# Causal attention with the two heads of a pair on two 64-row halves of TensorE

## What was changed

The key operand loses its zero half: each head of a pair now lies in its own 64 rows of both operands, and `scores` and `maxima` issue the pair as two matmuls of 58 and 54 rows that start at partitions 0 and 64 and write two banks. The mask's product, ident x late over 128 rows, becomes two products of 64 rows for each head. The 12 steps become 9, each with a full bank of 512 columns: narrow blocks share a bank, and ScalarE's exponential always reads 512 columns. VectorE still reduces each block by itself. The probabilities get three buffers of their own, so x stays in SBUF: `residual`, its stores and its loads go. The maxima are turned at step 2 through a bank of the maxima, no longer at step 5 through one of the values' banks. The memsets of the key and query operands go, and the load of a quad has 12 DMAs for 14.

```diff
-    k.residual = nc.dram_tensor("residual", [GROUPS, P, GT * E], F32).ap()
...
-                with sp.Fori(0, U) as u:
-                    wait_before(sp, n.added, u + 1)
-                    sp.dma_start(k.residual[bass.ds(u, 1)].rearrange("o p n -> p (o n)"),
-                                 x[:, bass.ds(GT * u, GT), :].rearrange("p t e -> p (t e)")).then_inc(s_kept, 16)
-                sp.wait_ge(s_kept, 16 * U)
...
-        prob = k.x[:, 2 * BT:, :].rearrange("p t e -> p (t e)").rearrange("p (a h n) -> p a h n", a=2, n=G)
+        PROBS = 3
+        prob = sb("d_prob", [P, PROBS, HEADS, G])
...
-        keys, queries = sb("d_keys", [P, QUADS, HEADS, S], F32R), sb("d_queries", [P, QUADS, QPAIRS, S], F32R)
-        ident_r, late = sb("d_ident_r", [P, P], F32R), sb("d_late", [P, P], F32R)
+        USED, BARE = TOP_ROW + 2, TOP_ROW
+        keys, queries = sb("d_keys", [P, QUADS, QPAIRS, S], F32R), sb("d_queries", [P, QUADS, QPAIRS, S], F32R)
+        ident_r, late = sb("d_ident_r", [P, SLOTS, P], F32R), sb("d_late", [P, SLOTS, P], F32R)
...
-        S_STEPS = [(qg, kt) for qg in range(2) for kt in range(GT * (qg + 1))]
-
-        M_STEPS = [(3, 0), (2, 0), (1, 0), (0, 0), (4, 0), (5, 0), (6, 0), (7, 0), (7, 1), (6, 1), (5, 1), (4, 1)]
+        S_TILES = [[(0, 0, 0, 0)], [(0, 1, 128, 0), (0, 3, 384, 384)], [(0, 2, 256, 0), (1, 6, 256, 256)],
+                   [(1, 0, 0, 0)], [(1, 1, 0, 0)], [(1, 2, 0, 0)], [(1, 3, 0, 0)], [(1, 4, 0, 0)],
+                   [(1, 5, 128, 0), (1, 7, 384, 384)]]
+
+        M_TILES = [[(3, 0, 4, 0)], [(0, 0, 1, 0), (2, 0, 3, 1)], [(1, 0, 2, 0), (5, 4, 2, 2)], [(4, 0, 4, 0)],
+                   [(5, 0, 4, 0)], [(6, 0, 4, 0)], [(7, 0, 4, 0)], [(7, 4, 4, 0)], [(4, 4, 1, 0), (6, 4, 3, 1)]]
...
-                    def scores(n, h):
...
-                        pe.matmul(banks[:, S_BANK + (HEADS * n + h) % BANKS, 0:G - at],
-                                  keys[:, quad, h, kt * P:(kt + 1) * P],
-                                  queries[:, quad, h // SLOTS, qg * G + at:(qg + 1) * G], start=True, stop=True)\
-                          .then_inc(s_s, 1)
+                    def scores(n, p):
+                        first = HEADS * n + SLOTS * p
+                        i = SCORES * u + first
+                        if not (isinstance(i, int) and i + SLOTS <= BANKS):
+                            pe.wait_ge(s_exp, i + SLOTS - BANKS)
+                        for part, (qg, kt, at, off) in enumerate(S_TILES[n]):
+                            for slot in range(SLOTS):
+                                rows = slice(ROWS * slot, ROWS * slot + USED)
+                                last = pe.matmul(banks[:, S_BANK + (first + slot) % BANKS, off:off + G - at],
+                                                 keys[rows, quad, p, kt * P:(kt + 1) * P],
+                                                 queries[rows, quad, p, qg * G + at:(qg + 1) * G], start=True,
+                                                 stop=True)
+                                if part == len(S_TILES[n]) - 1:
+                                    last.then_inc(s_s, 1)
+
+                    def maxima(n, p):
+                        first = HEADS * n + SLOTS * p
+                        if not (isinstance(mu, int) and mu == 0 and first + SLOTS <= BANKS):
+                            tile = first + SLOTS - BANKS
+                            pe.wait_ge(s_reduced, REDUCES * mu + reduced(tile) if tile >= 0
+                                       else REDUCES * (mu - 1) + reduced(tile + SCORES))
+                        outs = [banks[:, MAX_BANK + (first + slot) % BANKS, :] for slot in range(SLOTS)]
+                        cols = late_columns(n)
+                        for part, (t, chunk, width, off) in enumerate(M_TILES[n]):
+                            for slot in range(SLOTS):
+                                rows = slice(ROWS * slot, ROWS * slot + BARE)
+                                last = pe.matmul(outs[slot][:, off * P:(off + width) * P],
+                                                 queries[rows, mquad, p, t * P:(t + 1) * P],
+                                                 keys[rows, mquad, p, chunk * P:(chunk + width) * P], start=part == 0,
+                                                 stop=not cols and part == len(M_TILES[n]) - 1, skip_group_check=True)
+                                if part == len(M_TILES[n]) - 1 and not cols:
+                                    last.then_inc(s_m, 1)
+                        for c in range(SLOTS if cols else 0):
+                            for slot in range(SLOTS):
+                                rows = slice(ROWS * slot, ROWS * (slot + 1))
...
+                                last = pe.matmul(out, ident_r[rows, c, :], masked, start=False, stop=c == SLOTS - 1,
+                                                 skip_group_check=True)
+                                if c == SLOTS - 1:
+                                    last.then_inc(s_m, 1)
...
-                        for h in range(HEADS):
+                        for p in range(QPAIRS):
                             if unit is not None:
-                                scores(n, h)
+                                scores(n, p)
                             if ahead is not None:
-                                maxima(n, h)
+                                if n == 2 and p == 0 and turned is not None:
+                                    pe.wait_ge(s_top_rows, 4 * turned[0] + turned[1] + 1)
+                                maxima(n, p)
...
-                            act.activation(prob[:, n % 2, h, 0:G - at], banks[:, S_BANK + i % BANKS, 0:G - at], ACT.Exp)\
+                            act.activation(prob[:, n % PROBS, h, :], banks[:, S_BANK + i % BANKS, :], ACT.Exp)\
                                .then_inc(s_exp, 1)
...
-                                dve.tensor_reduce(out, banks[:, MAX_BANK + (HEADS * n + h) % BANKS, 0:width], AX_X, ALU.max, negate=True)\
-                                   .then_inc(s_reduced, 1)
+                                for t, chunk, width, off in M_TILES[n]:
+                                    out = top_late[:, order, t - GT:t - GT + 1] if chunk else top[:, order, t:t + 1]
+                                    dve.tensor_reduce(out, banks[:, MAX_BANK + (HEADS * n + h) % BANKS,
+                                                                 off * P:(off + width) * P], AX_X, ALU.max, negate=True)\
+                                       .then_inc(s_reduced, 1)
...
-                    pool.memset(keys[:].bitcast(F32), 0.0).then_inc(s_set, 1)
-                    pool.memset(queries[:].bitcast(F32), 0.0).then_inc(s_set, 1)
-                    pool.wait_ge(s_set, 2)
...
-                for g in range(1, GROUPS):
-                    sp.dma_start(*residual(g)).then_inc(s_x, 16)
```

More of the change, by code:

```diff
@@ L1499, in attention_causal, with diagonal, diagonals, reduced @@
         SCORES = HEADS * STEPS
-        LOADS = SLOTS * 7
+        REDUCES = HEADS * sum(len(tile) for tile in M_TILES)
+        LOADS = SLOTS * 6
         LAG = 2
[L1503 to L1508, removed]
+        def diagonal(n):
+            return [off for qg, kt, at, off in S_TILES[n] if kt >= GT * qg]
+        DIAG = sum(bool(diagonal(n)) for n in range(STEPS))
+        def diagonals(n):
+            return sum(bool(diagonal(m)) for m in range(n))
+        def reduced(tile):
+            n, h = divmod(tile, HEADS)
+            return sum(HEADS * len(M_TILES[m]) for m in range(n)) + h * len(M_TILES[n])
+        def late_columns(n):
+            return [(off + width - 1) * P for t, first, width, off in M_TILES[n] if first + width == t + 1]
         def is_first(b):
@@ L1593, in attend @@
                 def attend(unit, ahead, turned, norm, settled):
[L1594 to L1598, removed]
                     if turned is not None:
@@ L1611, in attend @@
                         load(sp, b + 1, quad)
[L1612 to L1620, removed]
+                schedule(sp, project_qk, lambda b: None, attend, lambda b, more: None, lambda b: None)
             def split_view(t, m, kt):
@@ new lines, in maxima @@
+                    def maxima(n, p):
[16 more added lines that the diff above has]
+                        for c in range(SLOTS if cols else 0):
+                            for slot in range(SLOTS):
+                                rows = slice(ROWS * slot, ROWS * (slot + 1))
+                                out, masked = outs[slot][:, cols[0]:cols[0] + P], late[rows, c, :]
+                                if len(cols) == 2:
+                                    blocks = outs[slot].rearrange("p (k n) -> p k n", n=P)
+                                    out = blocks[:, cols[0] // P::(cols[1] - cols[0]) // P, :][:, 0:2, :]
+                                    masked = masked.unsqueeze(1).to_broadcast([ROWS, 2, P])
+                                last = pe.matmul(out, ident_r[rows, c, :], masked, start=False, stop=c == SLOTS - 1,
```

(53 more changed lines are left out.)

119 lines of the change are left out of this document (38 added, 81 removed).

## What the kernel has to compute

```python
def reference(...):
    x = L0_attn_x
    x = x + _layernorm(_L0_attn_ref(_layernorm(x), ...))
    x = x + _layernorm(_L0_ffn_ref(_layernorm(x), ...))
    x = x + _layernorm(_L1_attn_ref(_layernorm(x), ...))
    x = x + _layernorm(_L1_ffn_ref(_layernorm(x), ...))
    return x

def _L1_attn_ref(x, Wq, Wk, Wv, Wo):
    ...
    scores = jnp.einsum('bhqd,bhkd->bhqk', q, k) / jnp.sqrt(jnp.float32(HD))
    rel = (jnp.arange(s)[None, :] - jnp.arange(s)[:, None]).astype(jnp.float32)
    scores = scores - (m * rel)[None]          # m: one slope per head
    scores = jnp.where(causal_mask[None, None], scores, -jnp.inf)
    attn = jax.nn.softmax(scores, axis=-1)
    out = jnp.einsum('bhqk,bhkd->bhqd', attn, v)
    return out.transpose(0, 2, 1, 3).reshape(b, s, d) @ Wo.T
```

## Baseline

| what | value |
|---|---|
| median of three runs | 1773.21 us |
| lowest and highest | 1770.3, 1778.16 us |
| span of the profiled execution | 1772.3 us |
| TensorE busy in it | 1474.0 us, 83% |
| VectorE busy | 1150.7 us, 65% |
| ScalarE busy | 797.5 us, 45% |
| GpSimd busy | 566.8 us, 32% |
| first and last matmul of `maxima` and `scores` | 827.4 to 1522.5 us |

### Profiler output for the unedited kernel

One profiled execution on the slowest core, in us unless ns is written; L12 is line 12 of the kernel. 1 busy time (PEld: TensorE's weight loads), 2 busy tenths in 40 slices (PEclk: granted clock), 3 DMA queues, 4 the chain that ended last, 5 costly groups with the idle time before them and its releaser, 6 DMA issues. The chain is left out here.

```text
span 1772.3 us, 28367 instructions
## 1 busy us (share of the span) xinstructions
PE 1474.0 (83%) x8601; PEld 1072.0 (60%) x8601; DVE 1150.7 (65%) x2445; ACT 797.5 (45%) x1509; POOL 566.8 (32%) x765
## 2 busy tenths in 40 slices
PE   2887887757897999935989998999899998558997
PEld 2464545435686888924656665666666664346776
DVE  4678878673344666453977766776777671256886
ACT  2333333213454333221156655665566667445552
POOL 1341516044212555460112222222222223214664
PEclk9888878767898999967799999999999999858999
DMA  4000000009760000049424523452353210040001
GB/s 142 0 1 1 1 0 0 1 1 182 145 149 1 1 24 24 36 94 178 81 76 83 99 38 122 62 100 38 120 81 57 45 43 2 24 145 1 25 24 48
DMA packets 87544, 101.57 MB, mean 57 GB/s; under 512 B 51840, under 2 KB 66608, under 8 KB 85872
## 3 DMA queue, kind: packets, MB, share of 16 engines
q1 hardware_dynamic: 68314, 90.55, 22.1%
q10 hardware_dynamic: 17910, 8.67, 2.5%
q0 software_dynamic: 1184, 0.70, 0.6%
HBM read 68.82 MB, written 29.36 MB: 55 GB/s over the span
## 5 line engine op out<-in xcount | busy, mean ns | idle before, releaser
L1880 ACT ACTIVATE x<-banks 128x512 f32<-128x512 f32 (+3 forms) x768 | 337.7, 495 | 236.7 <-PE banks L1715 232.2
L1993 DVE TENSOR_REDUCE d_top<-banks 128x1 f32<-128x512 f32 (+3 forms) x512 | 270.5, 583 | 90.5 <-PE banks L1732 61.4
L2097 POOL TENSOR_SCALAR_AFFINE_SELECT x<-x 128x128 f32<-128x128 f32 x512 | 147.7, 292 | 559.2 <-ACT x L1880 547.9
L1715 PE MATMUL banks<-d_queries,d_keys 128*128 128x512 f32 (+3 forms) x768 | 294.3, 392 | 23.6 <-ACT x L1880 13.5
L1728 PE MATMUL banks<-d_keys,d_queries 128*128 128x512 f32 (+3 forms) x768 | 282.9, 377 | 22.1 <-DMA d_queries<-d_scratch 12.1
L1715 PEld LDWEIGHTS banks<-d_queries,d_keys 128*128 128x128 f32 x768 | 143.8, 190 | 136.4 <-ACT x L1880 101.9
L1728 PEld LDWEIGHTS banks<-d_keys,d_queries 128*128 128x128 f32 x768 | 151.9, 198 | 53.2 <-DVE d_top L1993 26.6
L1751 PE MATMUL banks<-x,d_value 128*17 128x512 f32 (+3 forms) x1536 | 161.2, 491 | 1.1 <-POOL x L2097 0.9
L1993 DVE TENSOR_REDUCE d_top_late<-banks 128x1 f32<-128x512 f32 (+3 forms) x256 | 112.4, 486 | 39.6 <-PE banks L1732 37.8
L1732 PE MATMUL banks<-d_late,d_ident_r 128*128 128x128 f32 x512 | 123.0, 241 | 0.0
L2439 POOL TENSOR_TENSOR f_square<-f_relu 128x512 f32<-128x512 f32 x64 | 85.4, 1359 | 84.5 <-ACT f_relu L2316 84.3
(11 more groups left out here) (358 smaller groups left out, 3496.3 us busy)
## 6 DMA issues: line engine op xcount, KB each, us to landing
d_keys<-d_scratch SPq DMA_DIRECT2D x93, 128.0 KB
d_queries<-d_scratch SPq DMA_DIRECT2D x93, 128.0 KB
x<-residual SPq DMA_DIRECT2D x8, 1024.0 KB, 7.6
d_scratch<-d_part_hi SPq DMA_DIRECT2D x32, 256.0 KB, 2.2
d_scratch<-d_part_lo SPq DMA_DIRECT2D x32, 256.0 KB, 3.1
c_raw_b<-in_L_ffn_fc_B_dram SPq DMA_DIRECT2D x20, 256.0 KB, 5.6
c_raw_a<-in_L_ffn_fc_A_dram SPq DMA_DIRECT2D x20, 256.0 KB, 3.7
x<-in_L_attn_x_dram SPq DMA_DIRECT2D x4, 1024.0 KB, 8.9
```

Of the source, the lines that this page charges most:

```text
L1715: pe.matmul(banks[:, S_BANK + (HEADS * n + h) % BANKS, 0:G - at], keys[:, quad, h, kt * P:(kt + 1) * P], queries[:, quad, h // SLOTS, qg * ...
L1880: act.activation(prob[:, n % 2, h, 0:G - at], banks[:, S_BANK + i % BANKS, 0:G - at], ACT.Exp)\
L1993: dve.tensor_reduce(out, banks[:, MAX_BANK + (HEADS * n + h) % BANKS, 0:width], AX_X, ALU.max, negate=True)\
L2097: pool.affine_select(out=tri, in_=tri, pattern=[[1, P]], compare_op=ALU.is_ge, fill=0.0, base=0, channel_multiplier=-1).then_inc(s_causal, 1)
```

## Measured

Change in run time: +1.3%.

The changed kernel takes 1797.42 us (median of 4 runs, 1789.66 to 1802.86) where the kernel before takes 1772.76 in the same comparison: the ratio is 1.0127, with a 95% interval of 1.0098 to 1.0156. Forecast were 1692 us. The change makes the kernel slower by 1.3%, 24.7 us between the medians.

A forecast was written before the change was run, and what follows sets the result against it. The prediction took TensorE to bound the kernel before and VectorE's reduces the full step after; 70 us from units with both jobs, perhaps 2 from each of the last two, and 8 at the ends gave 82: 1691, predicted 1692, 8 in 10 between 1645 and 1745.

The forecast's parts named there:

- TensorE sets the pace before, and VectorE's 2.48 us of reduces are next: Causal stage before: TensorE busy 78.25 of 80 us; VectorE's four reduces fill 2.48 of a 3.03 us full step.
- Scores and maxima of a step halve from 2.0 to 1.0 us: Full step: if both 64-row halves stream together, score and maximum time halves and TensorE needs some 2.0 to 2.1 us.
- VectorE then sets the step, 2.65 us with some lateness of TensorE, and a unit falls by 5 us: Units with both jobs: six full steps save 0.4 us each, six narrower widths some 0.5 each, from 41.0 us on average.
- the 70: Causal stage: 70 us saved in all, 5 us in each of the 14 of 16 units that have both jobs.
- The two units that only reduce gain nothing: Two units of the causal stage with maxima alone: VectorE already sets their pace, so no gain.
- The last two units, which have no maxima, gain some 2 us each, by fewer activations: Last two units of the stage: perhaps 2 us saved each, as ScalarE does 36 activations for 48.
- 8 us saved at the stage's ends: Both ends of the causal stage: tokens no longer go out and back, an estimated 8 us saved.
- The strongest way to the other side: the halves do not stream together, 1794 us: Units: nothing saved, mask products add about 1.8 us to each of 16, 29 less 8; slower overall had 0.08.

## Afterwards

### Why the prediction was wrong

The kernel went from 1772.8 to 1797.4 us where 1692 were forecast, with slower given 0.08.

**The main cause: the heads go to TensorE in pairs, and each pair waits for two of three banks.** With all products over 128 rows, the nine packed steps and the tokens in SBUF, the kernel took 1710.8 us when the heads were issued one by one, each waiting for one bank, and 1795.6 us when they were issued in pairs: 85 us for the issue in pairs alone. (Both of these kernels compute the first head's scores for both heads of a pair and leave out half of the mask and the second head's key rows.) Three things lie in the 85 us. A pair over 128 rows takes 0.56 us, where two products in turn take 0.46. A pair waits: 1.0 us of a unit's 35.4 is left idle on TensorE, 0.1 of 31.5 one by one. And the two units that have maxima alone take 36.7 us each in pairs, all of it at half speed, and some 24.5 one by one.

In the changed kernel the waits weigh more: TensorE is idle 4.2 us of a unit's 31.4. In pairs, a full step is a chain through two engines: scores of a pair, ScalarE's start, one exponential, scores and maxima of the other pair, products with the values. At the full clock that is 2.93 us in the changed kernel, while VectorE works 2.56 of it and TensorE's pieces sum to 2.48 (0.34 + 0.42 + 0.34 + 0.40 + 0.98). With the products with the values cut in two, one part after each pair, the step fell to 2.50 us, which shows that it was the chain. That kernel, with nothing left out, took 1762.0 us, 35 less than the changed one; with the products merely moved between the pairs the step stayed at 2.93 us and the kernel still took 1764.9, so most of the 35 us came by another way, in part by more time at the full clock (0.87 for 0.83 in the stage).

**The second cause: the two halves cost TensorE its clock.** They pay at the full clock: a unit with pairs takes 35.4 us over 128 rows and 31.4 on two halves. That makes good what the pairs cost and no more, since one by one over 128 rows it takes 31.5, and before the change 33.4. But they bring the kernel only from 1795.6 to 1797.4 us, nothing, since the mean granted clock falls from 0.899 to 0.848. In the causal stage it was 0.98 before and 0.83 after, and the extra time at half speed costs some 74 us, an estimate from what it costs a single unit (some 20 of the 211 us more at half speed lie in the second unit that has maxima alone). Narrow products can do this without any idle time: with both heads on one half of 52 to 54 rows, one after the other, TensorE was busy 80.00 of 80 us at 1.2 GHz and the kernel took 2063.4 us; over 128 rows it was busy 75.53 of 80 at 2.4 GHz. How much of the changed kernel's loss is the rows and how much its longer waits stays open: its pairs run on both halves at once, and TensorE was busy 70.28 of the same 80 us. In the two units that have maxima alone it is not the rows: the second takes 36.6 us on one half and 36.7 over 128 rows, both in pairs and at half speed throughout, but 24.8 one by one over 128 rows, at a clock of 0.72 like the 0.73 before. How few rows lower the clock these runs do not tell, and an extra product over 128 rows in each step did not bring it back (1908 us).

The Trainium skill, in "TensorE: Matmul & The Clock Gate", section "What's actually happening", has the clock set by how busy TensorE has been recently. The trace agrees in the second unit that has maxima alone, where TensorE was busy 23.79 of 24.90 us before, at 0.73, and 19.58 of 34.10 after, at 0.50. It differs in the kernel whose products use 52 to 54 rows of one half: busy 80.00 of 80 us, and still at the lower level.

Step by step:

- *TensorE sets the pace before, and VectorE's 2.48 us of reduces are next.* Right, though the reduces take 2.56 us a step after.
- *Scores and maxima of a step halve from 2.0 to 1.0 us.* Too much: four pairs take 0.34 to 0.42 us each at the full clock, 1.50 us a step. Two products side by side take 0.34 us where one after the other they take 0.46 (at 0.23), not 0.23.
- *VectorE then sets the step, 2.65 us with some lateness of TensorE, and a unit falls by 5 us.* This is the step that failed. I named the two of three banks, but weighed them only against VectorE's reduces; the chain goes through ScalarE's banks as well. At the full clock a step is 2.93 us, and a unit fell by 2.0 us (33.4 to 31.4), not 5. Over 14 units that is 42 us of the 70. What it fell by is what packing gives without any halves (31.5 one by one over 128 rows).
- *Nothing was said of TensorE's clock.* All terms were taken at 2.4 GHz. By the estimate this is the larger miss against the forecast, some 74 us beside the 42, and it turned a gain into a loss; between runs that differ in one thing the issue in pairs is the larger, 85 us.
- *The two units that only reduce gain nothing.* They lost: the second of them went from 24.9 us to 34.1, all of it at half speed, TensorE busy 19.58 us of it, and the first from 24.7 to 34.1.
- *The last two units, which have no maxima, gain some 2 us each, by fewer activations.* Together they went from 55.9 us (1466.6 to 1522.5) to 62.7 (1483.2 to 1545.9), at a clock of 0.72 for 1.00. With the heads one by one over 128 rows they took 49.2.
- *8 us saved at the stage's ends.* 14.4 were: 6.6 ahead, after the 9.4 that the first of the units above lost, and 7.8 behind.
- *The strongest way to the other side: the halves do not stream together, 1794 us.* The time is near, by luck: the mechanism is not this one. They do stream together: at half speed a pair of scores takes 0.59 us on two halves (1075.02 to 1075.61) and 1.01 us on one (1211.08 to 1212.09).

The sum, from the forecast of -81: less gained by the chain +42, clock +74, ends -6, together +29; measured were +25 between the medians. The two profiled executions, from which the terms are taken, lie only 15.6 us apart, so the terms are some 13 us too high together, and that their sum meets the medians is in part luck.

What stays open: why a pair over 128 rows takes 0.56 us and two products in turn 0.46 (weight loads that are no longer hidden would be one reason, not shown here), how the clock's loss splits between rows and waits, and what gives the clock back to narrow products.

### What to carry to other kernels

Before work is put in groups, draw the ring of buffers with the group as its unit: two of three banks for each pair leaves one to overlap with, and the engines that were full then wait for each other in a circle; the time of a step is the sum round that circle and not the largest engine. Half the rows in half the time is no gain if the clock halves, so read the granted clock of the stage in the very first trace of a kernel with narrow products. And test the parts of a change apart: here packing into full banks and keeping the tokens in SBUF came to 61 us without halves and pairs (1771.98 to 1710.78), and were buried under the rest. That kernel leaves out the second head's key operand, which would take another 32 KB of each partition (4 quads x 2 pairs x 1024 x 4 bytes), and its loads; whether all of it fits and how much of the 61 us then stays, no run shows.

### What the runs showed of the hardware that was not expected

- TensorE's granted clock depended on the rows that the products use: same columns, same order, 52 to 54 rows 0.741 in the mean and 128 rows 0.899. In the units with maxima alone, where TensorE was busy some 27.7 of 36.7 us, it was 0.50 with either.
- Two products on different halves overlap, but a pair of 512 columns took 0.34 us from its start to that of the next at 2.4 GHz, and 0.59 us at 1.2 GHz, where one product of 512 columns took 0.23 (over 128 rows, one by one) and 0.43 (1209.26 to 1210.11 for two, both heads on one half). The same page of the Trainium skill, in "Part 3: Packing small matmuls", has products on different row groups run concurrently, and the trace agrees: one after the other a pair took 1.01 us at 1.2 GHz.
- A product over 128 rows set between products on 52 rows delayed the next weight load at 1.2 GHz: it started 0.73 us after the product did (857.88 to 858.61), 0.30 us after its 512 columns had streamed.
